# Block numbers of a value pass loaded one register a group instead of four registers a turn

## The chip, the cores and the metric

The kernel runs on one core of a Trainium2 chip. The metric is the device time of one execution in microseconds (us). The core's engines are TensorE (PE in the profile, PEld for its weight loads), VectorE (DVE), ScalarE (ACT), GpSimd (POOL) and SyncE (SP). Each has its own sequencer, which takes the instructions of its own stream in order. Register work (arithmetic on loop counters, loads of a register from on-chip memory, branches) is done by the sequencer itself. The profile books such records as PEq, PEldq or ACTq and doesn't count them as busy.

## What is computed

Four graph layers in a row over 3125 nodes with 128 features and 103125 edges sorted by target node: a transformer layer, a two-layer GCN, three GATv2 layers and a normalised GCN, each followed by a residual sum and a layer norm. The change is in the first of them, whose core is a softmax over the edges of a node:

```python
    scores = jnp.sum(Q[tgt] * K[src], axis=-1) / math.sqrt(DK)      # 8 heads of 16
    smax = jax.ops.segment_max(scores, tgt, num_segments=n)
    sexp = jnp.exp(scores - smax[tgt])
    ssum = jax.ops.segment_sum(sexp, tgt, num_segments=n)
    alpha = sexp / (ssum[tgt] + 1e-16)
    messages = alpha[:, :, None] * V[src]
    agg = jax.ops.segment_sum(messages, tgt, num_segments=n).reshape(n, HID)
```

## The kernel before

The nodes are cut into 25 blocks of 128 and the edges into steps of up to 128 edges, all of one block. Four steps are a group (`GROUP`), and there are 832 steps, or 208 groups (`STEP_GROUPS`). The table `B.blocks` in on-chip memory holds the block number of each step, one byte each, so that one 32-bit register holds the four numbers of a group.

The layer runs in stages. `dot_scores_and_adjacency` gathers the rows of the source nodes (POOL, four indirect DMAs a group), forms the dot products of query and key (PE, DVE) and, beside it, builds an adjacency matrix, whose tiles ACT moves from PSUM to `stage`. Its loop on ACT treats two groups as a pair: it loads three registers from `evac_table`, takes from the first the number of blocks that must have been stored (`need`, L1275), waits for `room` and `zed`, and then writes the next indices (`ask`, `index_ring`, L1242), for which POOL's gathers wait. `segment_softmax` turns the scores into the unnormalised weights `extra`.

`value_pass` (L2658 and on) forms the sums of the weighted values for each node. Its loops on all engines run over 52 turns (`TURNS`) of four groups (`BODY_GROUPS`), and every tile has four slots, one for each group of a turn:

- SP loads the values of a group (`vals`).
- DVE makes the one-hot matrices of the edges' target nodes (`vhot`, L900) and the weighted values (`mix`, L2734). It begins a group as soon as PE is done with the one that used the slot before (`used`).
- ACT and POOL make the bf16 copy of the one-hot matrices (`vhot_b`) and split the weights into three bf16 parts (`parts`).
- PE waits for all of them (L2747 to L2749), runs a product of zeros over one bank of PSUM (L2750, 512 columns, which adds nothing), and then for each of the four steps two products: `vhot` by `mix` in fp32 (L2753, which the profile shows as two halves) and `vhot_b` by `parts` in bf16 (L2756). Where they are added in PSUM follows from the step's block number, so that two register instructions a step compute the address out of the group's register.

The registers are loaded by `BlockRegisters.load` (L919), at the start of each turn, ahead of everything else: all four of the turn with one instruction. The passes over the edges in the graph attention layers, later in the program, load theirs with the same line one register at a time, twice a group. What is queued on PE stands in the order of the program; no planner moves it.

Of the kernel before, what the change touches and what calls it, by code (L numbers as in the profile page):

```python
# [21 lines left out]
I32 = mybir.dt.int32  # L22
ALU = mybir.AluOpType
# [8 lines left out]
BLOCKS = -(-N_NODES // P)  # L32
GROUP = 4
# [13 lines left out]
BODY_GROUPS = BODY // GROUP  # L47
# [34 lines left out]
NEED_FIELD = 256  # L82
# [88 lines left out]
def over_groups(t):  # L171
    return t.rearrange("p (k d) -> p k d", d=D)
# [280 lines left out]
def load_edge_rows(eng, rows, edges, first, sem):  # L453

    left = N_EDGES - first - FULL_ROWS * EDGES_PER_ROW
    assert 0 < left <= EDGES_PER_ROW
    for a, b in ((0, EVEN_ROWS), (EVEN_ROWS, FULL_ROWS)):
        eng.dma_start(rows[a:b, :], edges[first + a * EDGES_PER_ROW:first + b * EDGES_PER_ROW].rearrange("(p j) -> p j", j=EDGES_PER_ROW)
                      ).then_inc(sem, 16)
    eng.dma_start(rows[FULL_ROWS:FULL_ROWS + 1, 0:left], edges[N_EDGES - left:N_EDGES].rearrange("(p j) -> p j", p=1)).then_inc(sem, 16)  # L460


class EdgeOrder:
# [21 lines left out]
    def fetch(self, eng, dst):  # L485

        load_edge_rows(eng, self.follow, dst, 1, self.follow_in.sem)
# [415 lines left out]
def field(value, shift, values, most, unit=1):  # L903

    over = value // (1 << shift) if shift else value
    return (over % values).with_bounds(min_val=0, max_val=most) * unit


class BlockRegisters:
# [6 lines left out]
    def load(self, first, groups, n):  # L916
# [2 lines left out]
        self.eng.load(regs, self.B.blocks[0:1, bass.ds(n * GROUP, groups * GROUP)].bitcast(I32))  # L919
        return [self.eng.snap(r, donate=True, min_val=0, max_val=(1 << 30) - 1) for r in regs]  # L920

    def block(self, four, k):
        return field(four, 8 * k, 32, BLOCKS - 1)

# [253 lines left out]
def dot_scores_and_adjacency(B, A, table, heads, query_parts, logits, loads):  # L1178
# [6 lines left out]
    with ExitStack() as ctx:  # L1185
# [6 lines left out]
        at = B.sb(ctx, "at_hot", [P, A_HOTS, A_GROUP, SPAN])  # L1192
# [5 lines left out]
        hots, weighed, summed, copied, room, stored = (  # L1198
            B.count("adj_" + n) for n in ("hots", "weighed", "summed", "copied", "room", "stored"))
# [9 lines left out]
        with nc.Block() as block:  # L1209
# [29 lines left out]
            @block.scalar  # L1239
            def _(eng):  # L1240
                def ask(n, q):
                    eng.activation(B.index_ring[:, q * GROUP:(q + 2) * GROUP],  # L1242
                                   B.edge_src[:, bass.ds(n * GROUP, 2 * GROUP)], ACT.Copy).then_inc(index.sem, 1)

                def make_hot_t(n, slot, ring, landed_at):
                    eng.wait_ge(asked.sem, asked.at(1) + n)
                    eng.wait_ge(local_in[ring].sem, landed_at)
                    eng.activation(off[:, slot, :], local[:, ring, :], ACT.Square, bias=B.part[:, 1:2]).then_inc(off_made.sem, 1)
                    eng.wait_ge(off_made.sem, off_made.at(1) + n)
                    eng.activation(hot_t[:, slot, :], off[:, slot, :], ACT.Relu, bias=B.part[:, 2:3], scale=-1.0  # L1250
                                   ).then_inc(hot_made.sem, 1)

                def fetch(n, slot):
                    eng.dma_start(local[:, slot, :], bass.AP(tensor=B.local_rows.tensor, offset=n * WIDE,
                                                             ap=[[0, P], [1, WIDE]])).then_inc(local_in[slot].sem, 16)

                def keep(n, q):
                    eng.dma_start(over_groups(B.spool[bass.ds(n * P, P), :]), group_rows(q, D)).then_inc(kept[q].sem, 16)

                pairs = RING_GROUPS // 2  # L1260
                regs = [[eng.alloc_register(f"evac{B.fresh()}") for j in range(A_TURN // 4)] for h in range(pairs)]
                for n in range(3):
                    fetch(n, n)
                for q in range(0, AHEAD, 2):
                    ask(q, q)
                make_hot_t(0, 0, 0, local_in[0].at(16))
                with eng.Fori(0, RING_TURNS) as i:
                    for q in range(RING_GROUPS):
                        n = i * RING_GROUPS + q
                        if q % 2 == 0:  # L1270
                            pair = i * (RING_GROUPS // 2) + q // 2
                            eng.load(regs[q // 2], A.evac_table[0:1, bass.ds(pair * (A_TURN // 2), A_TURN // 2)].bitcast(I32))
                            twos = [eng.snap(r, donate=True, min_val=0, max_val=(1 << 31) - 1) for r in regs[q // 2]]
                            need = field(twos[0], NEED_FIELD.bit_length() - 1, 32, BLOCKS - 1)
                            eng.wait_ge(room.sem, need + (room.at(0) + 1))  # L1275
                            eng.wait_ge(zed.sem, zed.at((AHEAD + 2) * 2) + n * 2)
                            ask(n + AHEAD, (q + AHEAD) % RING_GROUPS)
                        eng.wait_ge(off_made.sem, off_made.at(1) + n)
                        fetch(n + 3, (q + 3) % LOCALS)
                        ring = (q + 1) % LOCALS  # L1280
                        make_hot_t(n + 1, (q + 1) % 2, ring, local_in[ring].at(16 * ((q + 1) // LOCALS + 1))
                                   + i * (16 * RING_GROUPS // LOCALS))
                        for k in range(A_PAIRS):
                            j = (q % 2) * A_PAIRS + k
                            eng.wait_ge(summed.sem, summed.at(A_HOTS * A_PAIRS + k + 1) + n * A_PAIRS)
                            eng.wait_ge(copied.sem, copied.at(A_SLOTS + k - 1) + n * A_PAIRS)
                            write = field(twos[j // 2], 16 * (j % 2), READ_FIELD, A_LINE // (2 * WIN) - 1, 2 * WIN)
                            read = field(twos[j // 2], 16 * (j % 2) + READ_FIELD.bit_length() - 1, 8, A_SLOTS - 1, 512) + A_BANK * 512
                            eng.activation(stage[:, :].rearrange("p (h l) -> p h l", l=A_LINE)[:, :, bass.ds(write, 2 * WIN)]  # L1289
                                           .rearrange("p h (w d) -> p h w d", d=WIN),  # L1290
                                           B.ps[:, bass.ds(read, 512)].rearrange("p (w r) -> p w r", w=2)[:, :, 0:SPAN]
                                           .rearrange("p w (h d) -> p h w d", d=WIN), ACT.Copy).then_inc(copied.sem, 1)
                        for s in range(q * GROUP, (q + 1) * GROUP):
                            eng.wait_ge(landed[s].sem, landed[s].at(16) + i * 16)
                        keep(n, q)
                for r in sum(regs, []):
                    eng.free_register(r)

            @block.vector
# [1358 lines left out]
def value_pass(B, heads, extra, extra_width):  # L2658
# [7 lines left out]
    with ExitStack() as ctx:  # L2666
# [17 lines left out]
        with nc.Block() as block:  # L2684
# [53 lines left out]
            @block.tensor  # L2738
            def _(eng):
                eng.sem_inc(used.sem, BODY_GROUPS)  # L2740
                clear_sums(B, eng)
                blocks = BlockRegisters(B, eng, BODY_GROUPS)
                with eng.Fori(0, TURNS) as i:
                    fours = blocks.load(0, BODY_GROUPS, i * BODY_GROUPS)
                    for q in range(BODY_GROUPS):
                        n = i * BODY_GROUPS + q
                        eng.wait_ge(halved.sem, halved.at(2) + n * 3)  # L2747
                        eng.wait_ge(split.sem, split.at(2) + n * 2)
                        eng.wait_ge(mixed.sem, mixed.at(BODY_GROUPS + 1) + n)  # L2749
                        eng.matmul(B.bank(7), B.zeros[:, 0:P], B.zeros[:, :], start=False, stop=True, skip_group_check=True)  # L2750
                        for k in range(GROUP):
                            of_block = blocks.block(fours[q], k)
                            eng.matmul(B.ps[:, bass.ds(of_block * D, D)], hot[:, q, k, :],  # L2753
                                       mix[:, q, k * D:(k + 1) * D], start=False, stop=True,
                                       skip_group_check=True)
                            ins = eng.matmul(B.ps[:, bass.ds(of_block * PART_WIDE + EXTRA_AT, PART_WIDE)], hot_b[:, q, k, :], parts[:, q, k, :],  # L2756
                                             start=False, stop=True, skip_group_check=True)
                        ins.then_inc(used.sem, 1)
                blocks.free()
# [357 lines left out]
```

## Time and profile before

| | us |
|---|---|
| timed runs, median of 3 | 6169.95 |
| lowest and highest | 6169.24 and 6170.06 |
| profiled execution, span | 8199.2 |
| of it the value pass, 2036 to 2442 | 406 |

The profiled execution is longer than the timed ones by a third. All durations below are from it. A row of the timeline gives start, duration, engine, line and operands, and in brackets how long the engine was idle before and what ended that. A row of a line's own view gives the engine, the operation, the count, the shortest, median and longest duration in ns, and the first and last start in us.

### The profile page before, as it was taken

Reading aid. Unit: us, or ns where it says so; the run is one execution under the profiler, and the core shown is the slowest. Engines: PE = TensorE matmul, PEld = TensorE weight load, DVE = VectorE, ACT = ScalarE, POOL = GpSimd, SP = SyncE. Lnnn points to the kernel's source line nnn. Section 1 sums busy time; section 2 is a strip of 40 time slices with the busy share of each in tenths; the row PEclk is TensorE's granted clock in tenths of the full one; section 3 lists DMA queues with packets and bytes.
Section 4 is the critical chain, followed back from the end, with each engine's and each line's share of the span. In section 5 each row is a group of like instructions: output and inputs, shape, how many; then the busy total and the mean of one; then the engine's idle time right before and its main releaser. Section 6 shows DMA issues by size and latency. Waiting matters only on the chain. (4 is left out here: it accounts for less than half of the span.)

```text
span 8199.2 us, 128493 instructions
## 1 busy us (share of the span) xinstructions
PE 5007.5 (61%) x25366; PEld 3730.4 (45%) x25375; DVE 4287.8 (52%) x10883; ACT 2730.0 (33%) x6600; POOL 3533.6 (43%) x3882
## 2 busy tenths in 40 slices
PE   2677777774888935555556345555555355655557
PEld 2555555553664524444444334444444244444443
DVE  6555555556664145555555545554556445555554
ACT  1333333333542003333334323333334133333342
POOL 2544444442320044555554445555552555555520
PEclk7676677776999965555556556555556555555568
DMA  2444444443444722222222122222221222222215
GB/s 72 128 137 135 137 134 139 134 137 86 134 134 158 249 54 58 64 62 62 65 59 61 42 54 63 62 59 66 60 63 35 54 60 61 60 60 61 58 35 202
DMA packets 579250, 728.81 MB, mean 89 GB/s; under 512 B 90091, under 2 KB 424769, under 8 KB 578686
## 3 DMA queue, kind: packets, MB, share of 16 engines
q0 software_dynamic: 123968, 282.81, 14.9%
q1 hardware_dynamic: 304800, 350.53, 14.5%
q10 hardware_dynamic: 149918, 88.82, 4.0%
q8 instruction: 247, 4.05, 0.2%
q14 instruction: 317, 2.60, 0.1%
HBM read 601.07 MB, written 120.75 MB: 88 GB/s over the span
## 5 line engine op out<-in xcount | busy, mean ns | idle before, releaser
L1769 POOL DMA_INDIRECT rows<-scratch_gat,index x2496 | 2437.4, 977 | 2757.1 <-DVE mix L1997 1461.9
L2103 PE MATMUL sums<-xr_part,hot_t 128*128 x7524 | 1106.9, 283 | 786.2 <-issue 466.9
L2158 PE MATMUL sums<-mix,vhot 128*128 128x128 f32 x4992 | 1261.8, 421 | 91.0 <-issue 81.7
L2103 PEld LDWEIGHTS sums<-xr_part,hot_t 128*128 128x128 bf16 x7524 | 775.5, 121 | 1102.7 <-issue 945.7
L2011 DVE TENSOR_TENSOR z<-sums,rows 128x512 f32<-128x512 f32 x624 | 428.7, 687 | 1563.0 <-remote 1425.4
L1836 ACT ACTIVATE moved_sums<-sums x624 | 373.1, 598 | 2620.8 <-remote 1599.0
L932 POOL DMA_INDIRECT rows<-scratch_kv,index_ring x832 | 820.6, 986 | 887.5 <-ACT index_ring L1242 661.3
L2158 PEld LDWEIGHTS sums<-mix,vhot 128*128 128x128 f32 x4992 | 1044.4, 303 | 186.6 <-issue 142.6
L1368 PE MATMUL sums<-at_hot,lo_hot 128*128 128x200 f32 x2496 | 820.1, 493 | 16.4 <-issue 11.2
L1826 ACT ACTIVATE vhot<-iota,edge_local 128x128 f32<-128x128 f32 x2496 | 791.2, 392 | 0.1
L2154 PE MATMUL sums<-zeros 128*128 128x8 bf16 x624 | 114.7, 184 | 999.9 <-issue 551.5
L1368 PEld LDWEIGHTS sums<-at_hot,lo_hot 128*128 128x128 f32 x2496 | 622.2, 281 | 97.7 <-issue 68.9
L1353 PE MATMUL sums<-q_part,hot_t 128*128 x2496 | 406.8, 248 | 405.1 <-issue 367.8
L2154 PEld LDWEIGHTS sums<-zeros 128*128 128x128 bf16 x624 | 64.7, 104 | 1123.4 <-issue 1122.8
L1325 DVE TENSOR_TENSOR z<-sums,rows 128x512 f32<-128x512 f32 x208 | 143.9, 692 | 771.9 <-PE sums L1353 669.6
L1289 ACT ACTIVATE stage<-sums x624 | 299.6, 501 | 701.0 <-remote 580.8
L1353 PEld LDWEIGHTS sums<-q_part,hot_t 128*128 128x128 bf16 x2496 | 245.0, 102 | 601.6 <-issue 533.3
L1997 DVE TENSOR_TENSOR mix<-rows,alpha 128x256 f32<-128x256 f32 x1248 | 473.9, 422 | 65.5 <-issue 12.2
L2016 DVE SCALAR_TENSOR_TENSOR z<-z,gat_a 128x256 f32<-128x256 f32 x1248 | 475.3, 422 | 21.5
L1830 ACT ACTIVATE vhot<-vhot,part 128x512 f32<-128x512 f32 x624 | 451.2, 723 | 20.3
L2022 DVE TENSOR_REDUCE logits<-z 128x16 f32<-128x512 f32 (+1 forms) x624 | 428.9, 687 | 40.3
L1312 DVE TENSOR_SCALAR lo_hot<-iota,adj_lo,adj_w 128x128 f32<-128x128 f32 x1260 | 346.5, 362 | 0.0
(514 smaller groups left out, 6385.9 us busy)
## 6 DMA issues: line engine op xcount, KB each, us to landing
piece<-scratch_adj SPq DMA_DIRECT2D x90, 1280.0 KB, 6.3
local_ring<-scratch_local_rows SPq DMA_DIRECT2D x633, 128.0 KB
scratch_spool<-rows ACTq DMA_DIRECT2D x208, 256.0 KB, 2.6
vals<-scratch_spool SPq DMA_DIRECT2D x208, 256.0 KB, 2.6
scratch_adj<-stage SPq DMA_DIRECT2D x25, 1600.0 KB
rows<-scratch_gat,index POOLq DMA_INDIRECT x2496
local_ring<-scratch_local_rows ACTq DMA_DIRECT2D x211, 128.0 KB
mask<-scratch_masks SPq DMA_DIRECT2D x234, 80.1 KB
```

The source lines that it names most:

```text
L932: eng.indirect_dma_start(slots[:, s * width:(s + 1) * width], None, table, bass.IndirectOffsetOnAxis(ap=B.index_ring[:, s:s + 1], axis=0)) ...
L1353: ins = eng.matmul(B.ps[:, (q % 2) * 512 + k * D:(q % 2) * 512 + (k + 1) * D], hot_t[:, q % 2, k * P:(k + 1) * P], part[:, bass.ds(at_bloc ...
L1368: ins = eng.matmul(B.ps[:, bass.ds(here, SPAN)], lo[:, q % A_HOTS, k, :], at[:, q % A_HOTS, k, :], start=False, stop=True, skip_group_chec ...
L1769: eng.indirect_dma_start(rows[:, slot, q, k * LINE:(k + 1) * LINE], None, table, bass.IndirectOffsetOnAxis(ap=index[:, slot, s:s + 1], axis=0)
L1826: ins = eng.activation(hot[:, v % MIXES, k * P:(k + 1) * P], B.iota[:, :], ACT.Square, scale=-1.0, bias=B.edge_local[:, bass.ds(m * GROUP ...
L1830: eng.activation(hot[:, v % MIXES, :], hot[:, v % MIXES, :], ACT.Relu, bias=B.part[:, 2:3], scale=-4.0).then_inc(hot_v.sem, 1)
L1997: ins = eng.tensor_tensor(over_groups(mix[:, v % MIXES, :])[:, half, :].rearrange("p k (h d) -> p k h d", h=heads), lined(rows[:, of, v, : ...
L2011: eng.tensor_tensor(over_groups(zz), over_groups(B.bank(ASK_BANK + q % 2)), lined(rows[:, slot, q, :])[:, :, 0:D], ALU.add).then_inc(zed.s ...
L2016: ins = eng.scalar_tensor_tensor(out=half, in0=half, scalar=0.0, in1=a, op0=ALU.max, op1=ALU.mult)
L2022: eng.tensor_reduce(in_portion(lg[:, slot, 0:R], q), zz.rearrange("p (k h d) -> p k h d", k=GROUP, h=heads), X_AXIS, ALU.add).then_inc(red ...
L2103: ins = eng.matmul(B.ps[:, at + k * D:at + (k + 1) * D], hot_t[:, slot, k * P:(k + 1) * P], part[:, bass.ds(at_block, D)], start=(j == 0), ...
L2158: ins = eng.matmul(B.ps[:, bass.ds(of_block * D, D)], hot[:, v % MIXES, k * P:(k + 1) * P], mix[:, v % MIXES, k * D:(k + 1) * D], start=Fa ...
```

## The change

In `value_pass` the register of the first group is loaded once before the loop. Inside the loop each group loads the register of the group that follows it (`fetch`), behind its own product of zeros and ahead of its own eight products. The load of four registers at the turn's start is gone. In the last group of the last turn a register is loaded that nobody reads. `held` only hands out the register's value.

In `dot_scores_and_adjacency` the field `need` is no longer taken in an expression on a register of its own each time, but written into one register that is allocated once, by a division and a mask.

```diff
@@ class BlockRegisters
+    def fetch(self, at, n):
+        self.eng.load([self.regs[at]], self.B.blocks[0:1, bass.ds(n * GROUP, GROUP)].bitcast(I32))
+
+    def held(self, at):
+        return self.eng.snap(self.regs[at], min_val=0, max_val=(1 << 30) - 1)
@@ dot_scores_and_adjacency, scalar
+                need = eng.alloc_register(f"need{B.fresh()}")
...
-                            need = field(twos[0], NEED_FIELD.bit_length() - 1, 32, BLOCKS - 1)
-                            eng.wait_ge(room.sem, need + (room.at(0) + 1))
+                            eng.reg_alu(need, twos[0] // NEED_FIELD, 31, ALU.bitwise_and)
+                            eng.wait_ge(room.sem, eng.snap(need, min_val=0, max_val=BLOCKS - 1) + (room.at(0) + 1))
@@ value_pass, tensor
                 blocks = BlockRegisters(B, eng, BODY_GROUPS)
+                blocks.fetch(0, 0)
                 with eng.Fori(0, TURNS) as i:
-                    fours = blocks.load(0, BODY_GROUPS, i * BODY_GROUPS)
                     for q in range(BODY_GROUPS):
                         n = i * BODY_GROUPS + q
+                        four = blocks.held(q)
                         eng.wait_ge(halved.sem, halved.at(2) + n * 3)
                         eng.wait_ge(split.sem, split.at(2) + n * 2)
                         eng.wait_ge(mixed.sem, mixed.at(BODY_GROUPS + 1) + n)
                         eng.matmul(B.bank(7), B.zeros[:, 0:P], B.zeros[:, :], start=False, stop=True, skip_group_check=True)
+                        blocks.fetch((q + 1) % BODY_GROUPS, n + 1)
                         for k in range(GROUP):
-                            of_block = blocks.block(fours[q], k)
+                            of_block = blocks.block(four, k)
```

On PE, the start of a turn in the value pass of the kernel before. ISA and REGISTER_ALU are register instructions, TENSOR_LOAD is the load of registers:

```order
L2743 ISA
L919 TENSOR_LOAD blocks
L2747 ISA
L2748 ISA
L2749 REGISTER_ALU
L2750 MATMUL sums<-zeros 128x512
L2753 ISA
```

And in the changed kernel, where the lines from the loop on have moved down by eight or nine:

```order
L2751 ISA
L2756 ISA
L2757 REGISTER_ALU
L2758 MATMUL sums<-zeros 128x512
L923 ISA
L923 TENSOR_LOAD blocks
L2762 ISA
L2762 MATMUL sums<-mix,vhot 128x128
```

Between the start of a turn and the product of zeros the load and one register instruction are gone; behind it an address instruction and a load stand in the way of the first product. Each of the turn's other three groups looked like this on PE before:

```order
L2747 ISA
L2748 ISA
L2749 REGISTER_ALU
L2750 MATMUL sums<-zeros 128x512
L2753 ISA
L2753 MATMUL sums<-mix,vhot 128x128
```

and looks like this now:

```order
L926 ISA
L2756 ISA
L2757 REGISTER_ALU
L2758 MATMUL sums<-zeros 128x512
L923 ISA
L923 TENSOR_LOAD blocks
L2762 ISA
L2762 MATMUL sums<-mix,vhot 128x128
```

Here nothing is gone, and the same two instructions are added. On ACT, the start of a pair in the pass of dot scores, before:

```order
L1272 TENSOR_LOAD adj_evac_table
L1275 ISA
L1276 ISA
L1242 ISA
L1242 ACTIVATE index_ring<-edge_src 128x8
```

and in the changed kernel:

```order
L1279 TENSOR_LOAD adj_evac_table
L1281 REGISTER_ALU x2
L1282 ISA
L1283 ISA
L1248 ISA
L1248 ACTIVATE index_ring<-edge_src 128x8
```

Three register instructions between the load and the wait for `zed` take the place of one.

## Rows read from the trace of the kernel before

**Rows 1.** The page's head: span of the profiled execution.
```profile
span 8199.2 us, 128493 instructions
```
**Rows 2.** Windows view, dot pass and value pass: columns in its first row.
```profile
core 0: us, PE busy (x) PEld busy (x) DVE busy (x) ACT busy (x) POOL busy (x), PEclk, DMA share, GB/s
700.00:1900.00 1200.00, 881.12 (x3934) 660.07 (x3934) 642.67 (x1606) 429.10 (x802) 574.70 (x583) 0.71 0.48 135
2036.00:2442.00 406.00, 363.15 (x2701) 282.82 (x2699) 278.73 (x414) 208.46 (x620) 137.37 (x413) 1.00 0.48 132
```
**Rows 3.** Waits of the value pass: us in total, times, longest us.
```profile
DVE vhot L900 <- PE sums L2756: 121.3, 200, 1.3
...
PEld sums L2750 <- issue: 53.7, 65, 1.1
```
**Rows 4.** Timeline of PE in the value pass, a little more than one turn.
```profile
2199.18 0.18 PE L2756 MATMUL sums<-parts,vhot_b 128*128 128x32 bf16 x1
2200.18 0.39 PE L2750 MATMUL sums<-zeros 128*128 128x512 bf16 x1 [0.82 <-ACT parts L2701]
2200.40 0.44 PE L2753 MATMUL sums<-mix,vhot 128*128 128x128 f32 x2
...
2200.76 0.48 PE L2753 MATMUL sums<-mix,vhot 128*128 128x128 f32 x2
...
2201.93 0.39 PE L2750 MATMUL sums<-zeros 128*128 128x512 bf16 x1
...
2203.69 0.39 PE L2750 MATMUL sums<-zeros 128*128 128x512 bf16 x1
...
2205.41 0.39 PE L2750 MATMUL sums<-zeros 128*128 128x512 bf16 x1
...
2208.00 0.39 PE L2750 MATMUL sums<-zeros 128*128 128x512 bf16 x1 [0.82 <-ACT parts L2701]
```
**Rows 5.** PE's sequencer by lines, 2199.0 to 2200.1, in order of time.
```profile
L2743 PEldq COMPARE_BRANCH  x1: 208/208/208, 2199.1 to 2199.1; - x1
...
L2743 PEldq FUSED_REGOPS  x1: 59/59/59, 2199.4 to 2199.4; - x1
...
L919 PEldq TENSOR_LOAD <-blocks x1: 331/331/331, 2199.5 to 2199.5; - x1
...
L2747 PEldq FUSED_REGOPS  x1: 42/42/42, 2199.9 to 2199.9; - x1
...
L2748 PEldq FUSED_REGOPS  x1: 42/42/42, 2200.0 to 2200.0; - x1
...
L2749 PEldq ALU_OP  x1: 36/36/36, 2200.1 to 2200.1; - x1
```
**Rows 6.** PE's sequencer by lines, the whole value pass.
```profile
L919 PEldq TENSOR_LOAD <-blocks x51: 327/332/341, 2043.0 to 2434.7; - x51
...
L2753 PEldq FUSED_REGOPS  x831: 86/140/151, 2035.9 to 2441.7; - x167
...
L2756 PEldq FUSED_REGOPS  x831: 55/55/60, 2036.2 to 2441.9; - x167
```
**Rows 7.** L919 in a graph attention pass, 3200 to 4700: loads of one register.
```profile
L919 PEldq TENSOR_LOAD <-blocks x379: 2/301/723, 3204.9 to 4694.5; - x190
L919 PEldq FUSED_REGOPS  x355: 3/62/727, 3204.7 to 4521.0; - x178
...
L919 ACTq ALU_OP  x145: 35/35/38, 3201.4 to 4521.3; - x145
```
**Rows 8.** The same pass around 4305: two loads by line, then PE's timeline.
```profile
L919 PEldq TENSOR_LOAD <-blocks x1: 298/298/298, 4304.6 to 4304.6; - x1
...
L919 PEldq TENSOR_LOAD <-blocks x1: 302/302/302, 4305.1 to 4305.1; - x1
...
4304.09 1.35 PE L2103 MATMUL sums<-xr_part,hot_t 128*128 x12
4305.99 0.18 PE L2154 MATMUL sums<-zeros 128*128 128x8 bf16 x1 [0.55 <-issue]
```
**Rows 9.** The dot pass: ACT's line L1275, and POOL's wait for ACT.
```profile
L1275 ACTq FUSED_REGOPS  x78: 117/126/126, 653.5 to 1918.4; - x78
...
POOL rows L932 <- ACT index_ring L1242: 469.7, 72, 12.6
```

More of the change, by code:

```diff
@@ L1295, in _ @@
                         keep(n, q)
-                for r in sum(regs, []):
+                for r in sum(regs, []) + [need]:
                     eng.free_register(r)
```

## The prediction, made before the changed kernel had run

> **What bounds the kernel now.** I read four views, from wide to narrow. The page gives the span of the profiled execution, 8199.2 us [rows 1]. The timed runs have a median of 6169.95 us, 0.7525 of it. The profiled execution is so much longer that its prices can't be taken over without thought: this forecast works out the change in the profiled execution first and then scales it. The windows view shows the value pass, which the change rewrites: from 2036 to 2442 us, 406 us for 208 groups in 52 turns, 1.95 us a group. PE is busy 363 of the 406 us at a granted clock of 1.00, DVE 279, ACT 208, POOL 137 [rows 2]. So PE is the longest there. The waits view says the same from the other side: DVE waits 200 times for the last product of a group (121.3 us), and what PE's weight loads wait for is mostly "issue", 53.7 us in 65 waits, about once a turn [rows 3]: nothing in the profile is late, the instruction simply isn't issued yet.
>
> The timeline shows the rhythm of one turn: the products of zeros of its groups start at 2200.18, 2201.93, 2203.69 and 2205.41, and the next turn's at 2208.00 [rows 4]. The steps are 1.75, 1.76, 1.72 and 2.59 us, together 7.82 us, and 52 x 7.82 = 407 us is the pass. The fourth step is the longest, because PE stands still for 0.82 us at the turn's edge [rows 4]. What PE's sequencer did in it is in its own records [rows 5]: the compare and branch (0.208 us), a register instruction of the loop at 2199.4, the load of four registers at 2199.5 (0.331 us), then three register instructions at 2199.9, 2200.0 and 2200.1, then the product of zeros. Each of the last three takes 0.04 us and starts 0.1 us after the one ahead of it, so about 0.05 us lie between two records.
>
> Inside a group the sequencer is the bound as well. From one pair of products to the next it is 0.36 us (2200.40 to 2200.76), and of these 0.140 and 0.055 us are the two register instructions that compute the block's address for the two products [rows 4, 6]. The array could go faster: PE's weight loads are busy 282.8 us in the pass [rows 2], 1.36 us a group against 1.95. That share matters below.
>
> **What the change removes.** Once a turn the load of four registers, 0.332 us in the median of 51 [rows 6], with the 0.05 us behind it, and one register instruction: after the branch the new order has two before the wait for `mixed`, where the old one had three. The loop's register instruction starts at 2199.4 and the first of the three at 2199.9 [rows 5]. The 0.5 us between them go. 52 x 0.5 = 26 us off the path, since PE does nothing in that time. The rest of the 0.82 us, the branch and the waits, stays: this is why the edge of a turn can't be won back whole.
>
> **What it adds.** In each of 208 groups, right behind the product of zeros and ahead of the first product, an address instruction and a load of one register. No load of one register exists in the pass before, but the graph attention passes have them: median 0.301 us, with an address instruction of 0.062 us [rows 7]. Four registers cost 0.332 us, one costs 0.301: three more registers are worth 0.03 us. The price is in the load, not in the register, and splitting one load into four pays it four times. With 0.05 us behind each of the two it is 0.301 + 0.062 + 0.10 = 0.46 us a group. A pair of loads in the attention pass confirms it: they start at 4304.6 and 4305.1 [rows 8].
>
> What hides it? The product of zeros is meant to. But the first product starts 0.22 us after it even now [rows 4], and most of that is used already: the address of the first product is computed in it. A twentieth of a microsecond at most is left over, and it doesn't help, because the sequencer sets the rhythm of the products that follow and each is issued later by the whole 0.46 us. So 208 x 0.46 = 96 us are added and 26 us removed: **+70 us in the profiled execution**. The one load ahead of the loop costs 0.3 us once, and the last load of the last turn is read by nobody.
>
> The Trainium skill, "Runtime: NRT & Kernel Launch", on instruction fetch, has a load from HBM at about 200 ns for each register. By that rule four loads of one would cost what one load of four does, and the sum would be 4 x (0.20 + 0.16) less 0.8 + 0.15, about 0.5 us a turn or 25 us in all. This load reads on-chip memory, and the rows speak against it: 0.301 against 0.332 us [rows 6, 7].
>
> **The other edit**, in the pass of dot scores, on ACT: the register instruction of 0.126 us that takes the field out of the table's word [rows 9] becomes two of the kind that cost 0.035 us [rows 7], and the sum for the wait one of its own. In all about 0.07 us more for each of 104 pairs of groups, 7 us of ACT's sequencer. POOL waits there 469.7 us for ACT's `index_ring` [rows 9], so it is partly on the path: between 0 and +7, I take +4.
>
> **The sum** is 70 + 4 = +74 us on 8199.2. Now the scale. The sequencer's records cost in a profiled execution what they cost, and the timed one is shorter by a quarter; I don't know in which records the quarter lies. Scaled with the whole, 74 x 0.7525 = 56 us; unscaled 74. The least would be a timed run in which the sequencer is quick enough for the array to be the bound: then zero. I take 56, for which nothing has to be assumed of the one instruction: 6170 + 56 = **6226 us**, the value pass 17% longer than before.
>
> **The rivals.** Same time, within 12 us: the sequencer runs ahead of the array and the loads cost nothing. The trace shows that this happens. In the attention pass twelve products run from 4304.09 to 4305.44 while both loads go by, from 4304.6 on [rows 8]; only behind them PE stands still, 0.55 us. A load stops the sequencer, not the array. If in a timed run the array needs more than the sequencer's time, 1.36 us a group or somewhat more, the loads of both kernels are hidden and the time is 6170 (+4 from ACT). Against it: the load and the register instructions of a group are 0.301 + 0.062 + 4 x 0.195 + 0.125 = 1.27 us of the sequencer's own durations before any distance between records, too close to 1.36 to leave room for thirteen products' issue. The Trainium skill, "Advanced Engine Details and Errata", on the sequencer and the queue depths, states that rule in general: instructions of the engine are queued, up to 64 on TensorE, while the sequencer is at other work. The trace agrees with it in rows 8; in the value pass it shows no queue to live on.
>
> Faster: only the edge counts. If the queue holds enough inside a turn to hide 0.46 us in each group, but is empty at each branch, then only the removal is seen: 52 x 0.5 = 26 us, 6144 us. For it speaks that the 0.82 us appear at the edge alone [rows 4]. Against it, the sequencer's work over a turn grows by 4 x 0.46 - 0.5 = 1.34 us, and a queue that isn't filled at the edge has only the four groups to be filled in.
>
> Much slower: the clock falls. The pass has 1.00 now with PE busy 89%; the dot pass has 0.71 with PE busy 73% [rows 2]. After the change the value pass would be busy 363 of 476 us, 76%. If it fell to the lower level throughout, the 282.8 us of weight loads [rows 2] would take up to twice as long, up to 283 us more, and 6500 us in all with the loads of registers. Against it: the stops of 0.82 us at each edge don't bring it down today, and the new ones would be about half of that, four times a turn; so I give this little.
>
> **How the numbers follow.** Slower by the loads: 0.72. Slower with a fallen clock: 0.04. Same: 0.14. Faster: 0.10. A measurement of this kernel can tell 0.2% from no change, 12 us; the slower case has its least size near +15, where part of the loads is hidden. The range goes from 6165, which takes in the same case but not the faster one, to 6250, the unscaled sum with 6 us of room for the second edit and the loads being dearer than the median. Faster 0.10, same 0.14, slower 0.76.
>
> **What would show it.** In the profile after: a load of one register in every group, near 0.30 us; the first product some 0.65 us behind the product of zeros instead of 0.22; the idle time at a turn's edge down from 0.82 to about 0.3 us; a turn of about 9.2 us and a pass of about 476. If the first product follows at 0.22 us as before, the loads are hidden and the first step of the sum is wrong. If the profile shows the 70 us and the timed runs don't, the scale is wrong. If the granted clock of the pass is under 1.00, the last rival holds. If the pass is as long as forecast and the whole isn't, look at the dot pass.

## The result and the profile after

| | us |
|---|---|
| before, median of 4 runs beside it | 6170.01 |
| changed, median of 4 runs | 6232.43 |
| changed, lowest and highest | 6225.07 and 6246.92 |
| ratio, 95% interval | 1.0116, 1.0092 to 1.0140 |

The change makes the kernel slower. The two medians of the table are 62 us apart; the ratio on record is 1.0116, which is 72 us, with an interval of 57 to 86 us. The forecast was 6226, in a range of 6165 to 6250.

The page's head shows at once that the profiled execution was an ordinary one this time, unlike that of before [rows 1]:

```profile
span 6225.3 us, 129014 instructions
```

Where did the execution of 8199 us lose its time? Set beside it is a kernel that has the value pass of before and whose profiled execution took 6155 us (`need_only`, below), 2044 us less. The windows view over the dot pass and the attention passes of both gives the answer. Before:

```profile
204.00:1923.00 1719.00, 1249.28 (x5601) 936.18 (x5601) 916.14 (x2292) 609.95 (x1140) 819.51 (x832) 0.71 0.48 134
2968.00:7907.00 4939.00, 2703.11 (x14468) 2095.79 (x14471) 2548.07 (x6658) 1688.87 (x4409) 2460.32 (x2524) 0.57 0.25 58
```

`need_only`, with its value pass in the third row:

```profile
198.00:1407.00 1209.00, 993.62 (x5603) 786.05 (x5603) 917.54 (x2293) 604.85 (x1140) 834.33 (x831) 0.85 0.68 190
2446.00:5862.00 3416.00, 2439.78 (x14466) 2004.53 (x14466) 2559.85 (x6650) 1693.06 (x4407) 2508.18 (x2524) 0.61 0.34 84
1512.00:1917.00 405.00, 362.28 (x2692) 282.83 (x2691) 278.88 (x414) 207.70 (x620) 137.60 (x413) 1.00 0.45 133
```

510 us in the first and 1523 us in the others, together 2033 of the 2044: nearly all of it lies in the passes with gathers. The value pass takes the same time in both, 406 and 405 us [rows 2]. So the rows of before were right for the value pass, and only other stages were stretched.

After the change the value pass looks like this in the windows view and in the waits, which answer to [rows 2, 3]:

```profile
1510.00:1991.00 481.00, 408.57 (x2702) 285.00 (x2703) 279.37 (x415) 207.53 (x620) 137.49 (x413) 0.99 0.40 112
```

```profile
DVE vhot L900 <- PE sums L2765: 193.3, 201, 1.3
...
PEld sums L2762 <- issue: 114.5, 206, 0.6
...
PEld sums L2758 <- issue: 37.2, 108, 0.6
```

The pass is longer with the same work on DVE, ACT and POOL, by 73 us when it is measured from product to product (below); the ends of these windows are set by hand. "issue" has moved: at the product of zeros it fell from 53.7 to 37.2 us, and 114.5 us in 206 waits appeared at the first product of a group (L2762). One wait for each group is the load. The timeline of PE shows it, to be laid beside [rows 4]:

```profile
1701.89 0.39 PE L2758 MATMUL sums<-zeros 128*128 128x512 bf16 x1
1702.55 0.48 PE L2762 MATMUL sums<-mix,vhot 128*128 128x128 f32 x2 [0.26 <-issue]
...
1704.48 0.39 PE L2758 MATMUL sums<-zeros 128*128 128x512 bf16 x1 [0.33 <-issue]
```

The first product follows 0.66 us behind the product of zeros instead of 0.22, and a turn's edge has 0.33 us of idle time instead of 0.82. The sequencer's records between the two products, by line:

```profile
L923 PEldq FUSED_REGOPS  x1: 51/51/51, 1701.9 to 1701.9; - x1
L923 PEldq TENSOR_LOAD <-blocks x1: 310/310/310, 1702.0 to 1702.0; - x1
...
L2762 PEldq FUSED_REGOPS  x1: 97/97/97, 1702.4 to 1702.4; - x1
```

An address, a load, and only then the address of the first product, which so comes 0.44 us later than before.

### The profile page after: what moved, and what is told of

Same layout as the page of the kernel before. It is cut to its first block and busy times, and to the rows that moved or that the text cites. A ratio compares the mean times of both kernels' runs of the same rounds, so it can differ in the third digit from the quotient of the medians.

```text
span 6225.3 us, 129014 instructions
## 1 busy us (share of the span) xinstructions
PE 4527.5 (73%) x25366; PEld 3489.3 (56%) x25375; DVE 4306.0 (69%) x10883; ACT 2727.2 (44%) x6600; POOL 3599.7 (58%) x3882
## 5 line engine op out<-in xcount | busy, mean ns | idle before, releaser
L1776 POOL DMA_INDIRECT rows<-scratch_gat,index x2496 | 2488.4, 997 | 1341.9 <-issue 743.5
L2165 PE MATMUL sums<-mix,vhot 128*128 128x128 f32 x4992 | 1118.3, 394 | 3.3 <-issue 0.2
L2110 PE MATMUL sums<-xr_part,hot_t 128*128 x7524 | 995.4, 287 | 80.6 <-DVE hot_t L1915 60.0
L938 POOL DMA_INDIRECT rows<-scratch_kv,index_ring x832 | 836.3, 1005 | 363.8 <-issue 240.5
L2165 PEld LDWEIGHTS sums<-mix,vhot 128*128 128x128 f32 x4992 | 958.5, 286 | 50.9 <-issue 2.5
L2018 DVE TENSOR_TENSOR z<-sums,rows 128x512 f32<-128x512 f32 x624 | 428.2, 686 | 521.2 <-DMA rows<-scratch_gat,index 474.5
L1375 PE MATMUL sums<-at_hot,lo_hot 128*128 128x200 f32 x2496 | 660.1, 419 | 3.2
L1375 PEld LDWEIGHTS sums<-at_hot,lo_hot 128*128 128x128 f32 x2496 | 503.2, 233 | 61.5 <-issue 26.0
L1360 PE MATMUL sums<-q_part,hot_t 128*128 x2496 | 328.4, 237 | 179.2 <-issue 119.1
L1360 PEld LDWEIGHTS sums<-q_part,hot_t 128*128 128x128 bf16 x2496 | 229.7, 104 | 301.7 <-issue 248.7
L2762 PE MATMUL sums<-mix,vhot 128*128 128x128 f32 x1664 | 329.6, 325 | 54.2 <-issue 54.2
```

The source lines that it names most:

```text
L938: eng.indirect_dma_start(slots[:, s * width:(s + 1) * width], None, table, bass.IndirectOffsetOnAxis(ap=B.index_ring[:, s:s + 1], axis=0)) ...
L1360: ins = eng.matmul(B.ps[:, (q % 2) * 512 + k * D:(q % 2) * 512 + (k + 1) * D], hot_t[:, q % 2, k * P:(k + 1) * P], part[:, bass.ds(at_bloc ...
L1375: ins = eng.matmul(B.ps[:, bass.ds(here, SPAN)], lo[:, q % A_HOTS, k, :], at[:, q % A_HOTS, k, :], start=False, stop=True, skip_group_chec ...
L1776: eng.indirect_dma_start(rows[:, slot, q, k * LINE:(k + 1) * LINE], None, table, bass.IndirectOffsetOnAxis(ap=index[:, slot, s:s + 1], axis=0)
L2018: eng.tensor_tensor(over_groups(zz), over_groups(B.bank(ASK_BANK + q % 2)), lined(rows[:, slot, q, :])[:, :, 0:D], ALU.add).then_inc(zed.s ...
L2110: ins = eng.matmul(B.ps[:, at + k * D:at + (k + 1) * D], hot_t[:, slot, k * P:(k + 1) * P], part[:, bass.ds(at_block, D)], start=(j == 0), ...
```

## The experiments

Single runs of one kernel spread widely: 17 of the kernel before, in one batch, lie between 6143 and 6180 us. Two traces of the changed kernel have spans 22 us apart, and 15 of these lie in the dot pass. The length of the value pass repeats within 1 us. So I compare that length wherever the question is about the value pass. It is the time from the first to the last start of the 832 bf16 products, as in this row of the changed kernel (1511.5 to 1991.1 is 479.6 us):

```profile
L2765 PE MATMUL sums<-parts,vhot_b x832: 178/179/235, 1511.5 to 1991.1; 128*128 128x32 bf16 x167
```

All kernels but the one of before carry the ACT edit. The base of comparison for the value pass is therefore `need_only`. The runs were taken in three batches, in which the kernel before had medians of 6162.60 us (`need_only` to `two_loads`), 6158.89 and 6155.96 us (`pair_loads` and `eight_groups`); across batches the ratios can be compared better than the times.

| kernel | loads in the pass | value pass us | time us | ratio to before |
|---|---|---|---|---|
| before | 52 of four | 406.2 | 6170.01 | 1 |
| `need_only` | 52 of four | 405.9 | 6172.25 | 1.0014 (1.0001 to 1.0026) |
| changed, again | 208 of one | 478.7 | 6235.86 | 1.0118 (1.0096 to 1.0139) |
| `no_loads` | none | 376.9 | 6130.26 | 0.9941 (0.9923 to 0.9960) |
| `two_loads` | 208 of one | 479.0 | 6254.04 | 1.0139 (1.0115 to 1.0162) |
| `two_loads_used` | 416 of one | 559.9 | 6314.03 | 1.0250 (1.0231 to 1.0270) |
| `load_ahead` | 208 of one | 481.3 | 6244.68 | 1.0151 (1.0126 to 1.0176) |
| `turn_load_inside` | 52 of four | 414.1 | 6182.26 | 1.0042 (1.0026 to 1.0058) |
| `pair_loads` | 104 of two | 455.5 | 6215.96 | 1.0110 (1.0076 to 1.0144) |
| `eight_groups` | 26 of eight | 390.3 | 6159.50 | 1.0001 (0.9988 to 1.0015) |
| `sixteen_groups` | 13 of sixteen | 381.4 | 6145.90 | 0.9978 (0.9966 to 0.9991) |

### The ACT edit alone: `need_only`

```diff
-                            need = field(twos[0], NEED_FIELD.bit_length() - 1, 32, BLOCKS - 1)
-                            eng.wait_ge(room.sem, need + (room.at(0) + 1))
+                            eng.reg_alu(need, twos[0] // NEED_FIELD, 31, ALU.bitwise_and)
+                            eng.wait_ge(room.sem, eng.snap(need, min_val=0, max_val=BLOCKS - 1) + (room.at(0) + 1))
```

> Only the edit in the pass of dot scores: the field need is written by a division and a mask into one register; the value pass is that of the kernel before. Loads theory (the whole slowdown of 62 us is the loads in the value pass): 6170 to 6177 us, the value pass 405 us from the first to the last product of zeros, as in the trace of before. Rival (ACT's longer register work delays the gathers and carries a good part of the 62 us): 6190 us or more, and the dot pass longer than in the changed kernel's trace minus nothing, 1204 us.

6172.25 us beside 6162.60 for the kernel before in the same batch; the ratio is 1.0014 with an interval of 1.0001 to 1.0026, 1 to 16 us. The edit costs little, and the rival of 6190 us or more is out. The value pass is unchanged.

### The changed kernel again: `after_again`

> The changed kernel once more, as the reference for the others on this chip. 6225 to 6247 us, as its first four runs; value pass 479 us from the first to the last product of zeros.

It came as expected: 6235.86 us, the pass 478.7 us.

### No load in the loop: `no_loads`

```diff
-                blocks.fetch(0, 0)
+                for q in range(BODY_GROUPS):
+                    blocks.fetch(q, q)
...
-                        blocks.fetch((q + 1) % BODY_GROUPS, n + 1)
```

> The changed kernel without any load in the loop of the value pass: four registers are loaded once ahead of the loop and used in every turn, so the sums go to wrong blocks, with the same products. Loads theory: 208 x 0.46 = 96 us less than the changed kernel, 6136 us, value pass 383 us. Rival (the product of zeros hides part of each load, and the array sets the rest): less than 60 us, 6172 us or more, since only what stood out comes back.

The time is 6130.26 us, 106 us under the changed kernel, and the pass falls by 102.7 us: 0.49 us for each of the 208 loads, a little more than the 0.46 of the sum. The rival expected less than 60 us back. The same kernel also prices the load of before: 406.2 - 376.9 = 29 us, 0.56 us for each load of four. The kernel uses four registers, loaded once, in every turn: it leaves out the loads and their addresses and none of the products.

### Each load twice: `two_loads`, then `two_loads_used`

```diff
                         blocks.fetch((q + 1) % BODY_GROUPS, n + 1)
+                        blocks.fetch((q + 1) % BODY_GROUPS, n + 1)
```

> The changed kernel with the load of each group issued twice, one behind the other. Loads theory: again 208 x 0.46 = 96 us, 6328 us, value pass 575 us, the same step as from no load to one. Rival (the product of zeros hides part of the first load): the second load costs its full 0.46 us while the first cost less, so the step from one to two is the larger of the two by the hidden part, up to 0.2 us x 208 = 42 us.

This run tells nothing of a second load, because there was none: the trace holds 209 loads, as many as the changed kernel, since the compiler drops the copy.

```profile
L923 PEldq TENSOR_LOAD <-blocks x209: 296/302/320, 1523.1 to 2005.3; - x105
```

So it is the changed kernel once more (6254.04 us, pass 479.0 us), 18 us above `after_again` in the same batch, with an equal pass: that much two samples of one kernel can differ. In the second attempt the extra load goes to a register that the last step of the group uses:

```diff
+                again = eng.alloc_register(f"again{B.fresh()}")
...
+                        eng.load([again], B.blocks[0:1, bass.ds(n * GROUP, GROUP)].bitcast(I32))
+                        four_again = eng.snap(again, min_val=0, max_val=(1 << 30) - 1)
...
-                            of_block = blocks.block(four, k)
+                            of_block = blocks.block(four if k < GROUP - 1 else four_again, k)
```

> The changed kernel with a second load in each group, of the group's own numbers into a register of its own, which the last of the four steps uses, so that it can't be dropped. From no load to one the value pass grew from 376.1 to 478 us, 0.49 us a group. Loads theory (nothing is hidden): the second costs the same 0.49 us, the pass becomes 580 us and the time about 6337 us. Rival (the product of zeros hides x of the first load, and the second stands out wholly): more than 0.49 us a group by x.

The pass grows by 81 us, 0.39 us a group, less than the first load's 0.49 and not more. That is neither the number of the loads theory nor that of its rival. The loads themselves take as long as before (both lines, 208 each, at 302 and 307 ns), but the records show a difference: the first load has an address instruction of its own each time, the second only once a turn.

```profile
L923 PEldq FUSED_REGOPS  x208: 51/51/57, 1517.2 to 2076.1; - x104
L923 PEldq TENSOR_LOAD <-blocks x208: 296/302/330, 1517.3 to 2076.2; - x104
...
L2761 PEldq TENSOR_LOAD <-blocks x208: 297/307/322, 1517.8 to 2076.6; - x104
L2761 PEldq FUSED_REGOPS  x52: 42/42/42, 1517.7 to 2068.7; - x52
```

The array's clock is different too. The windows view has the granted clock at 0.87 here, against 1.00 with one load or none, so part of the pass runs at 1.2 GHz instead of 2.4:

```profile
1517.00:2078.00 561.00, 447.71 (x2700) 340.22 (x2700) 279.46 (x415) 207.59 (x620) 136.19 (x413) 0.87 0.32 96
```

In such a stretch the timeline has no idle time where the loads are; idle time comes back with the full clock:

```profile
1701.29 0.23 PE L2768 MATMUL sums<-parts,vhot_b 128*128 128x32 bf16 x1
1701.37 0.59 PE L2759 MATMUL sums<-zeros 128*128 128x512 bf16 x1
1701.88 0.79 PE L2765 MATMUL sums<-mix,vhot 128*128 128x128 f32 x2
...
1707.04 0.48 PE L2765 MATMUL sums<-mix,vhot 128*128 128x128 f32 x2 [0.18 <-issue]
```

At half clock a step's products take 0.64 us instead of 0.36, the array falls behind the sequencer, products wait in the queue, and loads pass behind them. Which of the two made the 0.39 us, the shorter price of the second load or the clock? The trace parts them, because it also has turns that ran wholly at full clock, such as this one (granted clock 1.00 from 1625 to 1636):

```profile
1625.22 0.39 PE L2759 MATMUL sums<-zeros 128*128 128x512 bf16 x1 [0.34 <-issue]
1627.95 0.39 PE L2759 MATMUL sums<-zeros 128*128 128x512 bf16 x1
1630.51 0.39 PE L2759 MATMUL sums<-zeros 128*128 128x512 bf16 x1
1633.08 0.39 PE L2759 MATMUL sums<-zeros 128*128 128x512 bf16 x1
1636.03 0.39 PE L2759 MATMUL sums<-zeros 128*128 128x512 bf16 x1 [0.34 <-issue]
```

Its steps are 2.73, 2.56, 2.57 and 2.95 us, together 10.81, and the mean is 10.80 us both of the seven turns that ran, like it, wholly at full clock with no fall just before them and of the other 44. So the fallen clock cost nothing here: what the array loses in such a stretch it makes up behind it, where products are waiting. With one load the mean turn is 9.25 us (`after`, 478.8 us for the 207 steps from group to group), and the median steps are 2.22, 2.21, 2.21 and 2.59. The second load therefore costs 0.35 to 0.37 us in three of four groups, its 0.307 us and the distance to the next record, and 0.51 in the turn's first group, in which it has its own address instruction. It is nowhere hidden at full clock, as the loads theory had it; only its price was set too high, by the address instruction that most second loads do without.

### Ahead of the product of zeros: `load_ahead`

```diff
                         four = blocks.held(q)
+                        blocks.fetch((q + 1) % BODY_GROUPS, n + 1)
...
-                        blocks.fetch((q + 1) % BODY_GROUPS, n + 1)
```

> The changed kernel with the load of each group ahead of the group's waits and its product of zeros instead of behind it. Loads theory (the product of zeros hides next to nothing): at most 0.05 us a group more, less one address instruction a turn, so the value pass 478 to 485 us and the time 6235 to 6242. Rival (the 512 columns hide what they last, 0.2 us): 42 us more, value pass about 520 us.

The pass is 481.3 us, 2 us longer than with the load behind the product of zeros, not 42. The product of zeros hides next to nothing. With the load ahead of it, the idle time only changes sides:

```profile
1701.22 0.39 PE L2759 MATMUL sums<-zeros 128*128 128x512 bf16 x1 [0.43 <-ACT parts L2708]
1701.44 0.47 PE L2762 MATMUL sums<-mix,vhot 128*128 128x128 f32 x2
```

"ACT parts" is named there, but what ACT does at that moment (from 1700.92) is for a later group and had itself waited for PE. The sequencer was late: its load runs from 1700.57, and its last record ahead of the product starts at 1701.13.

### The load of four, moved off the edge: `turn_load_inside`

```diff
-                blocks.fetch(0, 0)
+                kept = eng.alloc_register(f"kept{B.fresh()}")
+                for q in range(BODY_GROUPS):
+                    blocks.fetch(q, q)
...
-                        blocks.fetch((q + 1) % BODY_GROUPS, n + 1)
+                        if q == BODY_GROUPS - 1:
+                            eng.reg_alu(kept, four, 0, ALU.bitwise_or)
+                            four = eng.snap(kept, min_val=0, max_val=(1 << 30) - 1)
+                            eng.load(blocks.regs, B.blocks[0:1, bass.ds((n + 1) * GROUP, BODY_GROUPS * GROUP)].bitcast(I32))
```

> One load of four registers a turn, as in the kernel before, but moved from the turn's edge to behind the product of zeros of the turn's fourth group; that group's own number is copied to a fifth register first, and the ACT edit of the changed kernel is kept. Loads theory (a load costs the same wherever it stands): the load, its address and the copy cost 0.33 + 0.05 + 0.11 + 0.08 = 0.57 us a turn on top of the 376 us of no load, value pass about 406 us, as in the kernel before; time about 6172. Rival (behind the product of zeros it is hidden and only the count of loads did the harm): value pass 376 to 385 us, time about 6145.

The pass is 414.1 us, not under 385, and even 8 us over that of before. Moving the load of four behind the product of zeros gains nothing. The turn's fourth step has grown from 2.61 to 2.71 us, about the price of the copy (a record of 0.036 us and the distance to the next); the other steps are longer by up to 0.02 us, and no run shows why. The timeline has the edge at 0.34 us of idle time and a new 0.39 us in the group that loads:

```profile
1701.01 0.39 PE L2760 MATMUL sums<-zeros 128*128 128x512 bf16 x1
1701.79 0.48 PE L2767 MATMUL sums<-mix,vhot 128*128 128x128 f32 x2 [0.39 <-issue]
...
1703.70 0.39 PE L2760 MATMUL sums<-zeros 128*128 128x512 bf16 x1 [0.34 <-issue]
```

With `load_ahead` this separates place from count: the place is worth next to nothing, so the 73 us of the change are the count.

### One load for two groups: `pair_loads`

```diff
                 blocks.fetch(0, 0)
+                blocks.fetch(1, 1)
...
-                        blocks.fetch((q + 1) % BODY_GROUPS, n + 1)
+                        if q % 2:
+                            at = (q + 1) % BODY_GROUPS
+                            eng.load(blocks.regs[at:at + 2], B.blocks[0:1, bass.ds((n + 1) * GROUP, 2 * GROUP)].bitcast(I32))
```

> The changed kernel with one load of two registers in every second group (behind the product of zeros, for the two groups that follow) in place of one register in every group. If the price is a load's and not a register's, 104 loads of 0.49 to 0.50 us stand on top of the 376 us of no load: value pass 428 us, time about 6187. If two registers cost twice as much as one (0.6 us, as loads of two registers did in the dot pass with 0.548 us): value pass about 453 us, time about 6212.

The second case came true: 455.5 us, 0.76 us for each load. A load of two registers takes 0.546 us, nearly twice that of one, and more than that of four:

```profile
L2762 PEldq TENSOR_LOAD <-blocks x104: 530/546/553, 1521.8 to 1973.9; - x104
```

### Fewer, larger turns: `sixteen_groups` and `eight_groups`

The edit is shown against the value pass of the kernel before.

```diff
-                blocks = BlockRegisters(B, eng, BODY_GROUPS)
-                with eng.Fori(0, TURNS) as i:
-                    fours = blocks.load(0, BODY_GROUPS, i * BODY_GROUPS)
-                    for q in range(BODY_GROUPS):
-                        n = i * BODY_GROUPS + q
+                wide = 4 * BODY_GROUPS
+                blocks = BlockRegisters(B, eng, wide)
+                with eng.Fori(0, TURNS // 4) as i:
+                    fours = blocks.load(0, wide, i * wide)
+                    for h in range(wide):
+                        n, q = i * wide + h, h % BODY_GROUPS
...
-                            of_block = blocks.block(fours[q], k)
+                            of_block = blocks.block(fours[h], k)
```

`eight_groups` is the same with twice `BODY_GROUPS` and half the turns.

> A version that could beat both: PE's loop in the value pass runs over 13 turns of 16 groups with one load of 16 registers each, and the ACT edit of the changed kernel. Loads theory: groups inside a turn step by 1.73 us, an edge by 2.61 plus 12 x 0.01 us for twelve more registers; 195 x 1.73 + 13 x 2.73 = 373 us for the pass against 405, so about 6172 - 32 = 6140 us, 22 us below the kernel before. Rival (the edge's time is needed by DVE and ACT to catch up): the pass stays above 390 us.

> The version with 13 turns of 16 groups, but with 26 turns of 8 groups and loads of eight registers. The load of sixteen took 1.107 us where one takes 0.302 and four take 0.332. If a load costs by pieces of four registers (0.27 us for each piece of 16 bytes), eight registers take 0.60 us, an edge costs 0.38 + 0.60 + 0.16 us, and the pass is 356.5 + 26 x 1.13 = 386 us, the time about 6153. If it is 0.065 us for each register over four, the load takes 0.59 us, and the pass is the same; if something else made the sixteen slow, the load takes 0.37 us and the pass is 380 us.

`sixteen_groups` is faster than both kernels: 6145.90 us, a ratio of 0.9978 to the kernel before (0.9966 to 0.9991), 13 us, although it carries the ACT edit. `need_only` stood 10 us above the kernel before in its own batch, so the larger turns alone are worth about 23 us; the passes differ by 24.5. The pass is 381.4 us instead of the expected 373, because the load of sixteen takes 1.107 us and not the 0.45 I had reckoned: 13 x 0.65 = 8.5 us. `eight_groups` doesn't differ from the kernel before, 1.0001 (0.9988 to 1.0015); its load of eight takes 0.593 us, which fits both forms of the expectation, pieces of four (0.60) and so much for each register over four (0.59). Its pass of 390.3 us is 4 us over what they gave. The two loads by line, eight and then sixteen:

```profile
L919 PEldq TENSOR_LOAD <-blocks x26: 587/593/599, 1532.2 to 1911.9; - x26
```

```profile
L919 PEldq TENSOR_LOAD <-blocks x13: 1102/1107/1111, 1508.6 to 1865.1; - x13
```

This trace also shows what the array could do. At an edge it stood still for 1.60 us, the clock fell for some 3 us (a granted clock of 0.50), and products gathered in the queue. Behind such a stretch, at full clock, the groups follow each other in 1.46 us, as the weight loads of their products of zeros show:

```profile
1571.72 0.61 PE L2752 MATMUL sums<-zeros 128*128 128x512 bf16 x1 [1.60 <-ACT vhot_b L2704]
...
1577.67 0.10 PEld L2752 LDWEIGHTS sums<-zeros 128*128 128x128 bf16 x1
1579.13 0.10 PEld L2752 LDWEIGHTS sums<-zeros 128*128 128x128 bf16 x1
1580.59 0.10 PEld L2752 LDWEIGHTS sums<-zeros 128*128 128x128 bf16 x1
```

## Why the prediction was right, and where it wasn't

**What bounds the pass.** Right. The sequencer sets the rhythm, not the array: taking its loads away shortens the pass by 0.49 us for each (`no_loads`), with the same products on PE. The array's own need of 1.36 us a group "or somewhat more" was 1.46 us where it ran from a full queue (`sixteen_groups`), against the 1.73 us at which the sequencer issues a group inside a turn.

**The removal, 0.5 us a turn.** Right: the idle time ahead of the product of zeros at an edge fell from 0.82 to 0.33 us. From no load at all, the load of four costs 0.56 us a turn.

**The addition, 0.46 us a group.** Right in kind, a little small: 0.49 us by `no_loads`. The load took 0.302 us, as in the row it was taken from (0.301) [rows 7], and the first product came 0.66 us behind the product of zeros where 0.65 was forecast. The net came out at +73.4 us in the traces (406.2 to 479.6) against +70.

**The cover.** Right: next to nothing is hidden by the product of zeros. With the load ahead of it the pass is 2 us longer (`load_ahead`), and a second load behind it costs its full duration (`two_loads_used`).

**The price is in the load, not in the register.** Right for one register against four, and wrong as a general sentence. Two registers cost 0.546 us, more than four. I had read only two points, 0.302 and 0.332, and drew a line through them that the next ones don't lie on. The dot pass of before already had loads of two and of three registers, whose medians of 0.54 and 0.77 us would have shown it. Nothing of the forecast hung on it, but the estimate for `sixteen_groups` did.

**The ACT edit, +4 us.** In keeping with it: 1 to 16 us by `need_only`. The wait that it was read from belonged to a stretched stage, though: over the whole dot pass POOL waits 661.3 us for ACT's `index_ring` in the profile of before and 121.6 us in that of `need_only`.

**The scale, x 0.7525.** This step failed, and that the forecast of 6226 lies so near 6232 is luck. The unscaled sum was +74, the scaled one +56. Measured are 62 us between the medians and 72 us by the ratio (57 to 86) in the first comparison, and 73 us between the medians of the second, with the value pass longer by 73 us and the ACT edit by a few. The stretched execution had lost its time in the passes with gathers, and the value pass was as long there as in an ordinary one (406.2 and 405.9 us). So the factor belonged to stages that the change doesn't touch. A hint stood in the profile: the page puts 1425.4 and 1599.0 us of idle time down to "remote" in the attention passes, and the waits of the value pass have no such entry. The profile of `need_only`, which took 6155 us, puts no wait down to "remote". A factor for the whole must not be laid on a part whose own waits don't show what stretches the whole.

**The rivals.** "Same" needed the array as the bound; at 2.4 GHz it isn't. "Faster" needed the removal to count and the addition not; both count. The clock held in the changed kernel (0.99 and 1.00 over the pass in two traces) and fell with twice the loads (0.87), without costing time there. So the rival's condition was nearer than its 0.04 suggests, and its price was far too high. It added up to 283 us on top of the loads, but the two don't add: at half clock the array needs 2.80 us a group, as the products of zeros at 1650.51 and 1653.31 us in `two_loads_used` show, and the loads pass behind it:

```profile
1650.51 0.59 PE L2759 MATMUL sums<-zeros 128*128 128x512 bf16 x1
1653.31 0.59 PE L2759 MATMUL sums<-zeros 128*128 128x512 bf16 x1
```

208 x 2.80 = 582 us would be the pass of the changed kernel at half clock throughout, an estimate: some 100 us over the 480 measured, and not 283.

## What to carry to other kernels

When an engine's idle time is called "issue", count its sequencer's records: here a load of one register cost its 0.30 us, its address instruction and the distances between the records, 0.49 us in all, on either side of the product of zeros, and it was covered only where products were already waiting in the queue. Load registers seldom and in fours; make turns longer before moving loads about. And before scaling a sum from a profiled execution to the timed one, look in which stages the two differ.

## What the hardware showed that I had not expected

The duration of one load of registers from on-chip memory on PE, by number of registers: one 0.302, two 0.546, four 0.332, eight 0.593, sixteen 1.107 us. Four, eight and sixteen fit 0.07 us and 0.26 us for each four; one and two fit 0.06 us and 0.24 us for each single register. The loads of three registers in the dot pass are in keeping with the second: 0.76 us is the shortest of the changed kernel, and the medians are 0.77 us before and 0.98 after. Whether the place in memory from which the registers are loaded plays a part, no run varied. Why three or two registers are dearer than four stays open.

A load of registers holds up the sequencer and not the array. At half clock it disappears behind the array's backlog; at full clock, where no product is waiting, it is bare.

The granted clock of the pass was 1.00 with one load a group (`after_again`) and 0.85 to 0.90 in each hundred microseconds with two (`two_loads_used`), where PE, at full clock, stood idle for 0.62 to 0.78 us ahead of the first product of a group instead of about 0.3. And a stretch at half clock need not cost anything: in `two_loads_used` the backlog that it leaves was worked off behind it, and the turns were 10.80 us in the mean with and without it.
